# Attention with a quantised linear layer: a second place for turned sums, and reordered issue lists

### What does this kernel compute?

```
xn  = layernorm(x)                              # x: 4 x 4096 x 1024, f32
att = softmax(causal((xn Wq^T)(xn Wk^T)^T / 32)) (xn Wv^T)
W   = clip(round(kernel / s), -8, 7) * s        # s = max|kernel| / 7
out = x + att + xn W + bias + (xn a) b
```

### What does the change do?

`pxt(f)` for odd f of 9 and more moves to the two `ptb` buffers, now one tensor; the waits for the home to be free go back one sum further. `f0.0` waits for the blocks of `weff` singly. TensorE multiplies zeros four times after each of `m0.0` to `m0.2`. Tiles 16 to 21 are loaded into six slots, four of which lie where the turned tiles 16 to 23 go, so two more waits guard them. The lists of all engines are reordered: `gm0` moves before `s4.2`, `f` and `w` steps are spread, and `pd` steps come earlier in SyncE's list.

```diff
-X_SLOT = [n % 6 for n in range(16)] + [n % 2 for n in range(16, 24)] + [6 + n % 4 for n in range(24, NT)]
+X_SLOT = [n % 6 for n in range(16)] + [2, 3, 4, 5, 0, 1, 0, 1] + [6 + n % 4 for n in range(24, NT)]
...
 TENSOR_ORDER (the middle)
-s7.2 t6.0 t6.1 x6.0 t6.2 x6.1 s7.3 t6.3 x6.2 f0.0 w0.0 ... f3.1 w3.1 x6.3 t7.0 t7.1 x7.0 f4.0 w4.0 ...
+s7.2 t6.0 t6.1 x6.0 f0.0 w0.0 ... f4.1 w4.1 t6.2 x6.1 s7.3 t6.3 x6.2 x6.3 f5.0 w5.0 f5.1 w5.1 t7.0 f6.0 t7.1 x7.0 ...
 TENSOR_ORDER (the end)
-q39 f10.0 s12.0 s12.1 x11.0 s12.2 ... s12.6 x11.5 w10.0 s13.0 s13.1 x12.0 ... x12.6 f10.1 w10.1 s14.0 s14.1
-f11.0 s14.2 w11.0 x13.0 ... x13.6 f11.1 w11.1 s15.0 s15.1 f12.0 s15.2 w12.0 x14.0 ... x14.7 f12.1
-w12.1 f13.0 f13.1 w13.0 w13.1 f14.0 f14.1 x15.0 x15.1 w14.0 w14.1 x15.2 ... x15.7 f15.0 pt15 w15.0 f15.1 w15.1
+q39 x11.0 s12.0 s12.1 x11.1 ... s12.6 x11.5 s13.0 s13.1 f10.0 w10.0 s13.2 x12.0 ... x12.6 f10.1 w10.1 f11.0 w11.0 f11.1 w11.1
+s14.0 s14.1 x13.0 s14.2 ... x13.6 f12.0 w12.0 f12.1 w12.1 s15.0 s15.1 x14.0 s15.2 ... x14.7
+f13.0 w13.0 f13.1 w13.1 f14.0 f14.1 x15.0 x15.1 w14.0 w14.1 x15.2 ... x15.7 f15.0 pt15 f15.1 w15.0 w15.1
 SYNC_ORDER (the end)
-td11.2 td11.3 pd10 td11.4 td11.5 td12.0 td12.1 ... td13.4 pd11 td13.5 td13.6 td14.0 ... td14.7 pd12 td15.0 ... td15.7 pd13 pd14
+pd10 td11.2 ... td11.5 td12.0 pd11 td12.1 ... td13.4 pd12 td13.5 td13.6 td14.0 ... td14.3 pd13 td14.4 ... td15.4 pd14 td15.5 td15.6 td15.7
...
-    ptb = [sb(f"ptb{i}", [128, 512], BF16) for i in range(2)]
+    ptb_both = sb("ptb", [128, C], BF16)
+    ptb = [ptb_both[:, i * 512:(i + 1) * 512] for i in range(2)]
...
     def pxt(f):
-        return pxt_early[:, f * C:(f + 1) * C] if f < 8 else pxt_last[:, :]
+        if f < 8:
+            return pxt_early[:, f * C:(f + 1) * C]
+        return ptb_both[:, :] if f % 2 else pxt_last[:, :]
...
+                if i == 0 and j < 3:
+                    t.wait_ge(v_ab, NCH)
+                    for _ in range(4):
+                        t.matmul(bank[7][:, :], ptb[0][:, 0:128], ptb[0][:, :], start=True, stop=True)
...
-                if i == 0 and j == 0:
-                    t.wait_ge(v_q, NCH)
                 out_bank(j)
                 for cc in range(NCH):
+                    if i == 0 and j == 0:
+                        t.wait_ge(v_q, cc + 1)
...
 pd (SyncE), pt (VectorE)
-                if i >= 9:
-                    y.wait_ge(t_w[1], i)
+                if i >= 10:
+                    y.wait_ge(t_w[1], i - 1)
...
 xd (SyncE)
+                if i == 16:
+                    normalised(y, 17)
+                if i == 18:
+                    normalised(y, 19)
```

More of the change, by code:

```diff
@@ L89 @@
 xt8 q15 s1.0 s2.0 xt9 t0.0 s2.1 x0.0 t1.0 xt10 s3.0 x1.0 xt11 t2.0 s3.1 pt0 q16 t2.1 pt1 x2.0 x2.1
[L90 to L93, removed]
@@ L94 @@
-x7.2 x7.3 f6.0 w6.0 f6.1 w6.1 q24 q25 q26 q27 q28 q29 q30 q31 f7.0 s8.0 s8.1 w7.0 s8.2 s8.3 f7.1
-s8.4 s9.0 s9.1 w7.1 f8.0 s9.2 x8.0 s9.3 x8.1 s9.4 x8.2 x8.3 x8.4 s10.0 s10.1 f8.1 s10.2 x9.0 s10.3
[L96 to L103, removed]
+q17 q18 xt12 q19 xt13 q20 pt2 q21 q22 xt14 q23 xt15 t3.0 s4.0 s4.1 gm0 t3.1 x3.0 s4.2 x3.1 s5.0 pt3
+s5.1 s5.2 t4.0 t4.1 x4.0 t4.2 x4.1 x4.2 s6.0 s6.1 t5.0 t5.1 x5.0 s6.2 t5.2 x5.1 s6.3 x5.2 s7.0 s7.1
@@ new lines @@
+s7.2 t6.0 t6.1 x6.0 f0.0 w0.0 f0.1 w0.1 f1.0 w1.0 f1.1 w1.1 f2.0 w2.0 f2.1 w2.1 f3.0 w3.0 f3.1 w3.1
+f4.0 w4.0 f4.1 w4.1 t6.2 x6.1 s7.3 t6.3 x6.2 x6.3 f5.0 w5.0 f5.1 w5.1 t7.0 f6.0 t7.1 x7.0 t7.2 x7.1
+t7.3 x7.2 x7.3 w6.0 f6.1 w6.1 q24 q25 q26 q27 q28 q29 q30 q31 f7.0 s8.0 s8.1 w7.0 s8.2 s8.3 f7.1
+s8.4 s9.0 s9.1 w7.1 f8.0 s9.2 x8.0 s9.3 x8.1 s9.4 x8.2 x8.3 x8.4 s10.0 s10.1 f8.1 s10.2 x9.0 s10.3
+x9.1 s10.4 x9.2 x9.3 s10.5 x9.4 w8.0 w8.1 s11.0 s11.1 f9.0 x10.0 x10.1 x10.2 s11.2 s11.3 x10.3 s11.4
@@ new lines @@
+s11.5 x10.4 x10.5 w9.0 f9.1 w9.1 q32 q33 q34 q35 q36 q37 q38 q39 x11.0 s12.0 s12.1 x11.1 s12.2 s12.3
+x11.2 s12.4 x11.3 s12.5 x11.4 s12.6 x11.5 s13.0 s13.1 f10.0 w10.0 s13.2 x12.0 s13.3 x12.1 s13.4
+x12.2 x12.3 s13.5 x12.4 s13.6 x12.5 x12.6 f10.1 w10.1 f11.0 w11.0 f11.1 w11.1 s14.0 s14.1 x13.0
+s14.2 s14.3 x13.1 s14.4 x13.2 x13.3 s14.5 x13.4 s14.6 s14.7 x13.5 x13.6 f12.0 w12.0 f12.1 w12.1
+s15.0 s15.1 x14.0 s15.2 s15.3 x14.1 s15.4 x14.2 x14.3 s15.5 x14.4 s15.6 s15.7 x14.5 x14.6 x14.7
+f13.0 w13.0 f13.1 w13.1 f14.0 f14.1 x15.0 x15.1 w14.0 w14.1 x15.2 x15.3 x15.4 x15.5 x15.6 x15.7
@@ L104 @@
+f15.0 pt15 f15.1 w15.0 w15.1
 """
@@ L109 @@
 e0.0 q12 xt6 q13 q14 xt7 al0 q15 ln5 xt8 e1.0 t0.0 al1 xt9 e2.0 px0 t1.0 al2 xt10 e2.1 e3.0 xt11
[L110 to L113, removed]
+t2.0 px1 e3.1 t2.1 al3 q16 ln6 px2 q17 q18 xt12 q19 xt13 ln7 q20 q21 q22 xt14 q23 xt15 t3.0 e4.0
+t3.1 e4.1 ln8 px3 e4.2 al4 e5.0 t4.0 e5.1 t4.1 e5.2 t4.2 ln9 al5 px4 t5.0 e6.0 t5.1 e6.1 t5.2 ln10
+e6.2 e6.3 px5 al6 e7.0 t6.0 t6.1 e7.1 e7.2 t6.2 t6.3 e7.3 px6 al7 ln11 t7.0 t7.1 t7.2 t7.3 px7 q24
+q25 q26 q27 q28 q29 q30 q31 e8.0 e8.1 e8.2 e8.3 e8.4 al8 e9.0 e9.1 e9.2 e9.3 e9.4 ln12 al9 px8 e10.0
 e10.1 ln13 e10.2 e10.3 e10.4 ln14 e10.5 px9 al10 ln15 e11.0 e11.1 e11.2 e11.3 e11.4 e11.5 al11 px10
 q32 q33 q34 q35 q36 q37 q38 q39 e12.0 e12.1 e12.2 e12.3 e12.4 e12.5 e12.6 al12 px11 e13.0 e13.1
-e13.2 e13.3 e13.4 e13.5 e13.6 al13 e14.0 e14.1 px12 e14.2 e14.3 e14.4 e14.5 e14.6 e14.7 al14 e15.0
-e15.1 px13 e15.2 e15.3 e15.4 e15.5 e15.6 e15.7 al15 px14 px15
+e13.2 e13.3 e13.4 e13.5 e13.6 al13 px12 e14.0 e14.1 e14.2 e14.3 e14.4 e14.5 e14.6 e14.7 al14 px13
+e15.0 e15.1 e15.2 e15.3 e15.4 e15.5 e15.6 e15.7 al15 px14 px15
 """
@@ L123 @@
 st5.0 al0 nm8 st5.1 sc0 dg0 lt0 mx1.0 nm10 al1 mx2.0 dg1 lt1 mx2.1 sc1 al2 sc2 dg2 mx3.0 lt2 st6.0
[L124 to L138, removed]
+mx3.1 pt0 al3 st6.1 pt1 dg3 lt3 nm12 st7.0 sc3 st7.1 sc4 pt2 nm14 sc5 sc6 sc7 gs0 mx4.0 st8.0 ga0
@@ new lines @@
+mx4.1 st8.1 mx4.2 st9.0 al4 mx5.0 qd0 pt3 dg4 lt4 mx5.1 qd1 mx5.2 st9.1 al5 qd2 dg5 lt5 qd3 mx6.0
+st10.0 mx6.1 qd4 st10.1 mx6.2 qd5 mx6.3 al6 mx7.0 qd6 dg6 lt6 mx7.1 qd7 mx7.2 nm16 nm17 nm18 nm19
+w0.0 nm20 nm21 w0.1 w1.0 w1.1 w2.0 w2.1 w3.0 w3.1 st11.0 w4.0 w4.1 mx7.3 st11.1 al7 dg7 lt7 w5.0
+nm22 nm23 w5.1 w6.0 w6.1 mx8.0 mx8.1 w7.0 mx8.2 mx8.3 mx8.4 al8 ap8.0 lt8 ap8.1 mx9.0 ap8.2 mx9.1
+ap8.3 w7.1 ap8.4 mx9.2 mx9.3 st12.0 mx9.4 st12.1 al9 st13.0 ap9.0 lt9 ap9.1 mx10.0 ap9.2 nm24 ap9.3
+mx10.1 ap9.4 nm25 st13.1 mx10.2 nm26 mx10.3 nm27 mx10.4 st14.0 st14.1 mx10.5 st15.0 al10 nm28 st15.1
@@ new lines @@
+ap10.0 w8.0 ap10.1 w8.1 ap10.2 nm29 ap10.3 nm30 ap10.4 nm31 ap10.5 lt10 mx11.0 mx11.1 mx11.2 mx11.3
+mx11.4 mx11.5 al11 ap11.0 lt11 ap11.1 ap11.2 w9.0 ap11.3 ap11.4 ap11.5 w9.1 mx12.0 mx12.1 mx12.2
+mx12.3 mx12.4 mx12.5 mx12.6 al12 ap12.0 lt12 ap12.1 mx13.0 ap12.2 ap12.3 mx13.1 ap12.4 ap12.5 ap12.6
+w10.0 mx13.2 mx13.3 mx13.4 mx13.5 mx13.6 al13 ap13.0 lt13 ap13.1 ap13.2 ap13.3 ap13.4 ap13.5 w10.1
+ap13.6 w11.0 w11.1 mx14.0 mx14.1 mx14.2 mx14.3 mx14.4 mx14.5 mx14.6 mx14.7 al14 ap14.0 lt14 ap14.1
@@ L139 @@
+ap14.2 ap14.3 ap14.4 ap14.5 ap14.6 ap14.7 w12.0 w12.1 mx15.0 mx15.1 mx15.2 mx15.3 mx15.4 mx15.5
+mx15.6 mx15.7 al15 ap15.0 lt15 ap15.1 ap15.2 ap15.3 ap15.4 ap15.5 ap15.6 ap15.7 w13.0 w13.1 w14.0
+w14.1 pt15 w15.0 w15.1
 """
 SYNC_ORDER = """
-ld0 ld1 ld2 ld3 ld4 ld5 ld6 ld7 ld8 ld9 ld10 ld11 ld12 ld13 ld14 ld15 ld16 ld17 pd4 pd5 ld18 xd16
-ld19 xd17 ld20 xd18 ld21 xd19 pd6 xd20 ld22 xd21 ld23 pd7 xd22 xd23 td8.0 td8.1 td8.2 ld24 ld25
-td8.3 ld26 td8.4 ld27 td9.0 pd8 td9.1 td9.2 ld28 td9.3 td9.4 ld29 ld30 ld31 pd9 td10.0 td10.1 td10.2
@@ L145 @@
[L145 to L148, removed]
+ld0 ld1 ld2 ld3 ld4 ld5 ld6 ld7 ld8 ld9 ld10 ld11 ld12 ld13 ld14 ld15 ld16 ld17 ld18 ld19 ld20 ld21
+pd4 pd5 xd16 xd17 xd18 xd19 xd20 ld22 xd21 ld23 pd6 xd22 xd23 pd7 td8.0 td8.1 td8.2 ld24 ld25 td8.3
@@ L149 @@
+ld26 td8.4 ld27 td9.0 pd8 td9.1 td9.2 ld28 td9.3 td9.4 ld29 ld30 ld31 pd9 td10.0 td10.1 td10.2
+td10.3 td10.4 xd24 td10.5 xd25 xd26 xd27 xd28 xd29 xd30 xd31 td11.0 td11.1 pd10 td11.2 td11.3 td11.4
+td11.5 td12.0 pd11 td12.1 td12.2 td12.3 td12.4 td12.5 td12.6 td13.0 td13.1 td13.2 td13.3 td13.4 pd12
+td13.5 td13.6 td14.0 td14.1 td14.2 td14.3 pd13 td14.4 td14.5 td14.6 td14.7 td15.0 td15.1 td15.2
+td15.3 td15.4 pd14 td15.5 td15.6 td15.7
 """
@@ L728, in vector_program @@
                 v.wait_ge(t_pt, sums_to(i, False))
-                if i >= 9:
-                    v.wait_ge(t_w[1], i)
+                if i >= 10:
+                    v.wait_ge(t_w[1], i - 1)
                 v.tensor_copy(out=pxt(i), in_=ps_x[:, :]).then_inc(v_pt, 1)
```

### What did one profiled run look like?

How to read it: one execution, slowest core, us unless ns; L and a number is a source line. 1 busy time by engine, 2 the same in 40 slices (tenths; PEclk the granted TensorE clock), 3 DMA queues, 4 the chain that set the end, 5 groups by cost and what they waited for, 6 DMA issues and landing times.

```text
span 493.1 us, 7575 instructions; the slowest of 8 cores (488.9 to 493.1 us)
## 1 busy us (share of the span) xinstructions
PE 459.5 (93%) x2362; PEld 221.4 (45%) x2362; DVE 211.8 (43%) x431; ACT 147.8 (30%) x326; POOL 100.3 (20%) x86
## 2 busy tenths in 40 slices
PE   5799999999989989999999999999999996993996
PEld 1235865555434434444444444444443442441442
DVE  5429978677774323213485913024132141130111
ACT  4444787555330021133233123222212221111001
POOL 0001221128962343400200202000002020002220
PEclk9999999999999999999999999999999997997899
DMA  7994799901108959530586598202116042026311
GB/s 194 335 319 194 225 311 264 252 20 21 24 2 188 279 109 242 163 85 2 155 208 186 107 200 149 54 1 34 38 39 143 1 118 70 1 43 149 100 51 43
DMA packets 68838, 63.11 MB, mean 128 GB/s; under 512 B 57376, under 2 KB 57504, under 8 KB 68032
## 3 DMA queue, kind: packets, MB, share of 16 engines
q1 hardware_dynamic: 63904, 44.22, 35.6%
q0 software_dynamic: 4896, 18.42, 12.8%
HBM read 42.76 MB, written 8.39 MB: 104 GB/s over the span
## 4 chain that ended last, share of the span: by engine, by line
PE 71%; DMA 7%; SPq 7%; POOL 7%; issue 3%; DVE 2%; ACT 1%; DVEq 0%; POOLq 0%; ACTq 0%
PE bank L507 19%; PE bank L470 18%; PE bank L539 11%; PE bank L457 11%; PE bank L531 9%; DMA xnT<-wqk 4%; SPq L825 4%; DMA pxt<-pxn 3%; POOL xn L878 3%; SPq L780 2%; POOL xn L875 2%; POOL xn L881 2%; PE bank L372 2%; PE bank L429 1%; DVE weff L772 1%
## 5 line engine op out<-in xcount | busy, mean ns | idle before, releaser
L470 PE MATMUL bank<-xnT,qT 128*128 128x512 bf16 (+1 forms) x528 | 116.8, 369 | 0.7 <-ACT qT L587 0.4
L686 DVE TENSOR_REDUCE negm<-bank 128x1 f32<-128x512 f32 (+1 forms) x72 | 47.4, 660 | 127.9 <-PE bank L470 110.7
L507 PE MATMUL bank<-xn,xs 128*128 128x512 bf16 x400 | 93.0, 383 | 0.0
L597 ACT ACTIVATE pr<-bank,negm 128x512 bf16<-128x512 f32 (+1 forms) x72 | 48.0, 666 | 146.0 <-DVE negm L686 145.7
L470 PEld LDWEIGHTS bank<-xnT,qT 128*128 128x128 bf16 x528 | 51.4, 98 | 58.4 <-issue 1.3
L531 PE MATMUL bank<-weff,xnT 128*128 128x512 bf16 x256 | 60.0, 379 | 1.2 <-DVE weff L772 1.2
L507 PEld LDWEIGHTS bank<-xn,xs 128*128 128x128 bf16 x400 | 39.6, 99 | 47.4 <-issue 2.2
L888 POOL DMA_DIRECT2D out<-xr x15 | 8.8, 584 | 245.6 <-DVE xr L736 240.1
L457 PE MATMUL bank<-xnT,m_sb 128*128 128x512 bf16 (+1 forms) x320 | 57.9, 336 | 0.2 <-issue 0.2
L736 DVE TENSOR_TENSOR xr<-bank,xr 128x512 f32<-128x512 f32 x32 | 22.0, 691 | 84.0 <-PE bank L539 68.8
L539 PE MATMUL bank<-wv_sb,pxt 128*128 128x512 bf16 x128 | 33.9, 419 | 15.0 <-DMA pxt<-pxn 14.0
(11 more groups left out here) (78 smaller groups left out, 361.6 us busy)
## 6 DMA issues: line engine op xcount, KB each, us to landing
xnT<-xall SPq DMA_DIRECT2D x18, 512.0 KB, 7.1
xr<-xown POOLq DMA_DIRECT2D x16, 512.0 KB, 4.8
out<-xr POOLq DMA_DIRECT2D x15, 512.0 KB, 4.0
xs<-xall SPq DMA_DIRECT2D x14, 512.0 KB, 6.3
xn<-wqk SPq DMA_DIRECT2D x8, 512.0 KB, 11.0
xnT<-wqk SPq DMA_DIRECT2D x8, 512.0 KB, 18.0
xn<-wker SPq DMA_DIRECT2D x4, 1024.0 KB, 14.9
wv_sb<-wvT POOLq DMA_DIRECT2D x2, 1024.0 KB, 17.2
```

What stands on the lines that cost most here:

```text
L470: mm = t.matmul(ps_s[n % 2][:, 0:w], q_of(p)[:, cc * 512 + (p % 4) * 128:cc * 512 + (p % 4 + 1) * 128], tokens_T[:, b, cc, 0:w], start=(cc ...
L507: mm = t.matmul(ps_px[h][:, :], prob[:, k * 128:(k + 1) * 128], xn[:, L * C + h * 512:L * C + (h + 1) * 512], start=(L == 0), stop=(last a ...
L597: s.activation(out=pr[n % 8][:, 0:w], in_=ps_s[n % 2][:, 0:w], func=AF.Exp, bias=negm[p % 2][:, b:b + 1], scale=1.0, accum_out=lsum[p % 2] ...
L686: v.reduce_max(negm[p % 2][:, b:b + 1], ps_s[n % 2][:, 0:w], axis=AX.X, negate=True).then_inc(v_mx, 1)
```

### What were the times without the change?

| What | Value |
|---|---|
| time, median of 3 runs | 495.14 us (494.8 to 495.26) |
| the profiled execution | 494.64 us, span 493.1 us on core 1 |
| TensorE busy | 459.5 us (93%), 2362 matmuls |
| VectorE, ScalarE, GpSimd busy | 211.8, 147.8, 100.3 us |
| mean granted TensorE clock | 0.983 to 0.986 of full speed on the 8 cores |
| chain that ended last | TensorE 71%, DMA 7%, SyncE's queue 7%, GpSimd 7% |

### What was predicted before the run?

TensorE was taken to bound the kernel, busy 459.5 of 493.1 us. The terms summed as 495.1 - 19.5 - 1.0 + 1.0 = about 475.5 us, range 471.5 to 481.0.

### Did it help?

Faster: a run takes 2.9% less time than it did.

| | Before | Changed |
|---|---|---|
| time, median of 4 runs | 495.2 us (494.8 to 497.56) | 481.46 us (480.57 to 482.2) |
| ratio, with its 95% interval | | 0.9712 (0.9676 to 0.9749) |
| span of the profiled execution | 493.1 us, core 1 | 479.3 us, core 3 |
| mean granted TensorE clock, 8 cores | 0.983 to 0.986 | 0.989 to 0.996 |

What follows compares the result with a forecast made beforehand.

Steps and rivals of the forecast that it cites:

- The end: At the kernel's end, 14.0 us of waiting for turned sums and about 5.5 us of slow matmuls go: 19.5 us.
- What it feared: Sums' transposes, now ahead in queue, hold back probabilities' transposes; five `x` chains wait about 5 us each: 500 us; slower 0.03.
- Its cause: At the end, one home delays turning sum 11 until `w10.1` reads sum 10; its transpose queues behind five of tile 13.
- some 10 us of TensorE work: At the end, how much later the user of the turned sum would be put, given a second home.
- the step that failed: Six slots and the zero products feed stretches that wait for weight loads or have slack: near zero.
- The first output tile: Around `f0.0`, TensorE waits about 3 us instead of 1.2; `t7.0` loses most of a 2.8 us wait; +1.0 in the sum.
- Around the last tile: Setting `f15.1` between `pt15` and `w15.0` hides 1.0 us more.

### Why was the prediction right in direction and end, and 6 us too low?

The main cause of the 13.7 us: at the end of the kernel TensorE no longer waits for turned sums, 14.0 us before and none after, nor does it run the matmuls behind those waits at a granted clock of 0.50 to 0.68, about 5.5 us more, because the transposes of the sums stand earlier in SyncE's list, with a second buffer to go to. The middle gave about 6 of these some 20 us back. With the second home and the new end alone, the middle left as it was, the kernel took 475.19 us, ratio 0.9593, 20.2 us below the kernel before. What was forecast was 475.5 us, between 471.5 and 481.0. The measured 481.46 us lies 0.5 us above that; by the ratio of 0.9712, the 495.14 us that the forecast started from become 480.9, just inside.

**The end: right.** The prediction put 19.5 us on the waits and the slow matmuls behind them, and the stretch from `q32` to `x15.2` became 20.1 us shorter on the slowest cores, 19.4 by the medians of eight. Counting the slow matmuls beside the wait mattered: without them the sum would have been short by more than a quarter. What it feared, that the sums' transposes would hold back those of the probabilities, did not come: no `x` product waits for turned probabilities in the list of waits.

**Its cause: half right.** The prediction called the single home the cause and named the place in SyncE's queue beside it. The second home with all lists left alone took 494.71 us, ratio 0.9973 with an interval that holds 1, and TensorE still waited 14.1 us. What was waited for last was the transpose's place in an in-order list. The prediction named sums 11 and 12 and five transposes of tile 13; the waits of 4.7 and 8.1 us belong to sums 12 and 13, whose transposes stood behind all eight of tile 14 and all eight of tile 15. The trace before shows it for sum 12, on TensorE and in SyncE's queue:

```profile
399.24 1.89 PE L539 MATMUL bank<-wv_sb,pxt 128*128 128x512 bf16 x8
```
```profile
372.84 34.61 SPq L825 DMA_TRANSPOSE xs<-pr  x10
407.60 1.22 SPq L817 DMA_TRANSPOSE pxt<-pxn  x1
```

`w11.1`, which frees the home, ended at 401.0 us; the transpose `pd12` was issued only at 407.6, behind the ten that the list has between `pd11` and `pd12`. For sum 13 the home was free at 442.6 and the issue came at 448.9. The home is what makes the earlier place possible; with one home TensorE and SyncE would wait for each other for ever.

The prediction also had a later user, "some 10 us of TensorE work" on. That reading of the lists was wrong: `w11.0`, `w12.0` and `w13.0` start 67.6, 99.6 and 133.4 us after `q32` in the changed kernel, and 74.1, 111.0 and 152.5 us before, of which the waits and the slow matmuls up to there make 1, 6 and 17. So the users came 2 to 6 us earlier, not later, and cannot have hidden the wait; the transposes came earlier by more (`pd12` 70.9 us after `q32` instead of 105.9). No run moved the transposes alone, with TensorE's old order.

**The middle: the step that failed.** The prediction said that six slots and the zero products "feed stretches that wait for weight loads or have slack: near zero." What the zero products cost does not show: on the eight cores the first `q` products start at 44.5 to 46.9 us before and at 44.3 to 47.3 after. But with the six slots the new lists normalise six token tiles ahead of the first output tiles, and their six transposes leave at 144 to 155 us, where two had. Together with two token loads they share the DMA engines with the store of output tile 0 and the load of residual 2, which took 5.4 and 8.1 us. `f3.0`, the first product of output tile 3, waited 5.1 us for it, with 2.4 us of slow matmuls behind. That is 7.5 us. With the loads and transposes held back until the fourth residual had landed, this wait vanished on all cores, the way from the first `q` product to `q24` fell from 164.6 to 157.3 us (before: 157.7), and the ratio from 0.9712 to 0.9598. With the six slots kept, but the statistics of four tiles moved back, so that two transposes leave at 143 us and the others 11 us later or more, the wait of `f3.0` vanished as well and the kernel took 473.83 us, ratio 0.9566. So it is not the slots but the burst of transfers that they allow which the prediction had at nothing.

That DMAs issued from different engines run on the same 16 DMA engines and interleave is what the Trainium skill states in "DMA: Bandwidth & Descriptors", "Issuing engines are not separate DMA queues". The trace agrees: store and residual load are GpSimd's, the transposes SyncE's, and the DMA share stood at 1.03 to 1.07 in the three stretches of 5 us from 145 to 160.

**The first output tile: sizes off, in opposite directions.** The prediction had TensorE wait about 3 us for the last block of `weff`, and win most of a 2.8 us wait for turned probabilities. It waited 0 for `weff`: GpSimd's quantisation ended 3 us earlier, and TensorE arrived 2.4 us later than in the kernel before. Only 1.9 of the 2.8 us stood at `t7.1`, where `f6.0` was to hide them, and those went. The other 0.9 stood ahead of `x6.0` and stayed, and two more of the same size came before it, so that the list still shows 2.6 us. The sum was forecast at +1.0 us; without the crowding of the DMA engines the way from the first `q` product to `q24` takes 157.3 us, 0.4 less than before.

**Why TensorE came 2.4 us late (2.6 counted from the first `q` product) stays open.** Parting the neighbouring turning steps left the start of `x6.0` where it was (92.6 us behind the first `q` product, before 90.0), and so nearly did relieving VectorE (92.4). In each case waits on the other remained. Both at once was not tried.

**Around the last tile: right, and lost again.** For `f15.1` between `pt15` and `w15.0` 1.0 us was forecast. On all eight cores the way from `x15.2` to VectorE's last addition fell from 19.3 to 18.1 us. But from there to the end it took 3.1 us before and 3.7 to 3.9 after, so that of 1.2 us about half remained. The last store took 2.8 us to land instead of 2.0. With the new end alone it took 2.0, so it hangs on something that the changed kernel has ahead of the end. In every run that has it, and in none without, a load of 0.02 MB of instructions stands in the last microseconds too. That this load is the reason is not shown.

### What carries over to other kernels?

Here a second buffer won nothing while the transfer into it stood in an in-order list behind others: look at when the transfer was issued and at when its buffer had come free, and move the place with the buffer. When a change lets one engine run ahead, ask which DMAs it will then fire and what short chain of stores and loads runs at that time. Here a ring of two residual buffers, which had about 1 us to spare in the kernel before (`w2.0` was taken from its bank at 165.3 us, and `f3.0` started at 166.4), came to cost 7.5. Count a long TensorE wait together with the slow matmuls behind it. And count along the lists which step a row of the trace is, before naming it.

### What did the runs show of the hardware?

A load of 512 KB took 8.1 us to land beside six transposes of 256 KB each, two token loads and a second store, and 3.8 us (median of two) with the transposes and token loads held back; a store of 512 KB took 5.4 us, and 3.0 (median of three) with them held back. With the transposes alone held back the load took 5.05 us. In 5 us stretches full of transposes the DMA engines were busy all the time while moving only 135 to 217 GB/s:

```profile
145.00:150.00 5.00, 5.00 (x25) 2.25 (x24) 3.46 (x6) 0.00 (x0) 0.45 (x1) 1.00 1.03 135
150.00:155.00 5.00, 5.00 (x25) 2.25 (x23) 0.69 (x1) 0.00 (x0) 2.53 (x2) 1.00 1.07 217
```

With these transfers held back, a busy share of 0.49 moved 194 GB/s (155 to 160 us). So the busy share, not the bytes moved, told that the engines were full.
